# A first MLP product in float32 or as three float32r products of split factors

## The diff under test

In both layers of block 1, the first product of groups 1 to 3 is made of float32r factors. VectorE rounds `w1` to `w1_high` during the attention (at step N - 4) and the tokens of a group to `hT_high` (after the gate of chunk 1 of the group before). GpSimd subtracts, which gives `w1_low` and `hT_low`. TensorE adds up high x high, low x high and high x low in PSUM, three float32r matmuls where there was one in float32; the last chunk takes 128 columns in place of 85. `turn_h` and `out_ht` of the next group move from behind chunk 1 to behind chunk 0. Group 0, and block 2, keep the float32 product. The new tiles lie in the room of `v`.

```diff
@@ -40,6 +40,9 @@
 CH = [(0, 128), (128, 128), (256, HID - 256)]
 NC_ = len(CH)
 QK_SCALE = 8.0
+W1_ROOM = HID + CH[-1][0] + 128
+W1_PARTS = ((0, 2 * HID, 0), (2 * HID, W1_ROOM, 0))
+PART_TILES = 4
 
 
 CORES = 8
@@ -253,7 +256,15 @@
 
 
         qk = sb("qk", [P, N, 2 * INNER])
-        v = sb("v", [P, N + 1, HEADS, DH])
+        with ExitStack() as inner:
+            v = inner.enter_context(nc.sbuf_tensor(f"v_{which}", [P, N + 1, HEADS, DH], F32))
+        if which == 0:
+            sb("v_first", [P, INNER])
+            w1_parts = sb("w1_parts", [P, 2, W1_ROOM], F32R)
+            hT_parts = sb("hT_parts", [P, 2, 2, G * P], F32R)
+            sb("v_rest", [P, N * INNER - 2 * W1_ROOM - 4 * G * P])
+        else:
+            sb("v_all", [P, (N + 1) * INNER])
         mask = sb("mask", [P, N, P], BF16)
         ss = sb("ss", [P, N, 2 * HEADS])
         nrm = sb("nrm", [P, 2, 2 * HEADS, 2])
@@ -309,6 +320,9 @@
             late = qk[:, :, :].rearrange("p i n -> p (i n)")[:, N * 2 * INNER - mlp_size:]
         else:
             late = sb("late", [P, mlp_size])[:, :]
+        if which == 0:
+            w1_high, w1_low = w1_parts[:, 0], w1_parts[:, 1]
+            hT_high, hT_low = hT_parts[:, 0], hT_parts[:, 1]
         hT = late[:, 0:N * P]
         hid = late[:, N * P:][:, :2 * NC_ * W].rearrange("p (s c t) -> p s c t", s=2, c=NC_)
         gel = late[:, N * P + 2 * NC_ * W:][:, :2 * W].rearrange("p (s t) -> p s t", s=2)
@@ -516,9 +530,20 @@
 
                 if which == 0:
                     pool.wait_ge(S["rot"], TILE_BASE[L + 1])
+                    pool.wait_ge(S["w1_high"], 2 * (l + 1))
+                    for a, b, c in W1_PARTS:
+                        nc.gpsimd.tensor_tensor(w1_low[:, a:b], w1[:, c:c + b - a], w1_high[:, a:b].bitcast(F32),
+                                                ALU.subtract).then_inc(S["w1_low"], 1)
+                    pool.wait_ge(S["w1_low"], 2 * (l + 1))
                 pool.wait_ge(S["tk"], TILE_BASE[L + 1])
                 pool.wait_ge(S["tq"], TILE_BASE[L + 1])
                 nc.gpsimd.memset(hid[64:P, :, NC_ - 1, :], 1.0).then_inc(S["hid_ones"], 1)
+                if which == 0:
+                    pool.wait_ge(S["hid_ones"], L + 1)
+                    for g in range(1, NGR):
+                        pool.wait_ge(S["h_high"], (NGR - 1) * l + g)
+                        nc.gpsimd.tensor_tensor(hT_low[:, g % 2], hT[:, W * g:W * (g + 1)],
+                                                hT_high[:, g % 2].bitcast(F32), ALU.subtract).then_inc(S["h_low"], 1)
 
         @block.vector
         def _(dve):
@@ -702,6 +727,12 @@
                     if which == 1 and s == -1:
                         maxima(0, 0)
                         maxima(0, 1)
+                    if which == 0 and s == N - 4:
+                        dve.wait_ge(S["w_mlp"], 208 * (L + 1))
+                        dve.wait_ge(S["tk"], TILE_BASE[L] + PART_TILES)
+                        dve.wait_ge(S["tq"], TILE_BASE[L] + PART_TILES)
+                        for a, b, c in W1_PARTS:
+                            nc.vector.tensor_copy(w1_high[:, a:b], w1[:, c:c + b - a]).then_inc(S["w1_high"], 1)
                     if which == 0 and s == 0:
                         maxima(1, 0)
                         maxima(1, 1)
@@ -806,6 +837,10 @@
                         nc.vector.scalar_tensor_tensor(
                             out=hid[0:hc, g % 2, c, :], in0=ps[0:hc, 2 * (u % 2), 0:W], scalar=b1[0:hc, c:c + 1],
                             in1=gel[0:hc, u % 2, :], op0=ALU.add, op1=ALU.mult).then_inc(S["gate"], 1)
+                        if which == 0 and c == 1 and g + 1 < NGR:
+                            dve.wait_ge(S["hT"], 2 * (GROUP_BASE[L] + g + 2))
+                            nc.vector.tensor_copy(hT_high[:, (g + 1) % 2], hT[:, W * (g + 1):W * (g + 2)]
+                                                  ).then_inc(S["h_high"], 1)
                     if g == 0 and NP == 2:
                         half_rstd(1)
                     if g >= 1:
@@ -988,7 +1023,7 @@
                         past(act, S["gate"], NC_ * GROUP_BASE[L] + u - 1)
                         nc.scalar.activation(gel[0:hc, u % 2, :], ps[0:hc, 2 * (u % 2) + 1, 0:W], ACT.Gelu,
                                              bias=b1[0:hc, NC_ + c:NC_ + c + 1]).then_inc(S["gelu"], 1)
-                        if c == 1 and g + 1 < NGR:
+                        if c == 0 and g + 1 < NGR:
                             out_ht(g + 1)
                 if which == 0 and l + 1 == DEPTH:
                     K.bring_table(nc, ACT.Sqrt)
@@ -1286,12 +1321,23 @@
                     for c, (h0, hc) in enumerate(CH):
                         u = NC_ * g + c
                         past(pe, S["gate"], NC_ * GROUP_BASE[L] + u - 1)
-                        for half in range(2):
-                            mm = nc.tensor.matmul(ps[0:hc, 2 * (u % 2) + half, 0:W],
-                                                  w1[:, half * HID + h0:half * HID + h0 + hc],
-                                                  hT[:, W * g:W * (g + 1)], start=True, stop=True)
+                        if which == 0 and g > 0:
+                            if c == 0:
+                                pe.wait_ge(S["w1_low"], 2 * (l + 1))
+                                pe.wait_ge(S["h_low"], (NGR - 1) * l + g)
+                            products = ((w1_high, hT_high), (w1_low, hT_high), (w1_high, hT_low))
+                            for half in range(2):
+                                cols = slice(half * HID + h0, half * HID + h0 + P)
+                                for k, (weights, values) in enumerate(products):
+                                    mm = nc.tensor.matmul(ps[:, 2 * (u % 2) + half, 0:W], weights[:, cols],
+                                                          values[:, g % 2], start=k == 0, stop=k == 2)
+                        else:
+                            for half in range(2):
+                                mm = nc.tensor.matmul(ps[0:hc, 2 * (u % 2) + half, 0:W],
+                                                      w1[:, half * HID + h0:half * HID + h0 + hc],
+                                                      hT[:, W * g:W * (g + 1)], start=True, stop=True)
                         mm.then_inc(S["w1_mm"], 1)
-                        if c == 1 and g + 1 < NGR:
+                        if c == 0 and g + 1 < NGR:
 
                             pe.wait_ge(S["y_attn"], TILE_BASE[L + 1])
                             turn_h(g + 1)
```

More of the change, by code:

```diff
@@ L1998 @@
 unit above q_mm cos_part sin_part o_norm to rot tq tk qt kt scores neg_max exps ptr pt pv row_sum ot wo_mm y_attn
-hid_ones h_first h_first_tp hT_first h_stat h_aggr h_var h_sd h_rstd h_norm h_tp hT w1_mm gelu gate w2_mm y_mlp
+hid_ones h_first h_first_tp hT_first h_stat h_aggr h_var h_sd h_rstd h_norm h_tp hT w1_mm gelu gate w2_mm y_mlp w1_high w1_low h_high h_low
 x_first x_in ident_in x_attn x_ffn stored ln_stat ln_aggr ln_var ln_sd ln_rstd ln_y ln_y_pool
```

## The computation

```python
def _layer(x, wqkv, qs, ksc, wo, lg, lb, w1, b1, w2, b2):
    h = shift_token(x)
    q, k, v = jnp.split(h @ wqkv, 3, axis=-1)
    ...
    x = x + local_attention(q, k, v) @ wo
    h = shift_token(x)
    mu = h.mean(-1, keepdims=True)
    var = h.var(-1, keepdims=True)
    h = (h - mu) / jnp.sqrt(var + 1e-05) * lg + lb
    h = h @ w1 + b1                      # (tokens x 128) @ (128 x 682)
    a, g = jnp.split(h, 2, axis=-1)
    h = a * jax.nn.gelu(g, approximate=False)
    return x + h @ w2 + b2

x = x + 0.5 * ffn(layernorm(x))          # block 1, two layers
x = x + causal_attention(layernorm(x))
x = x + 0.5 * ffn(layernorm(x))          # block 2, same weights
```

## Baseline

| what | value |
|---|---|
| time, median of 3 runs | 742.79 us (725.39, 742.79, 743.35) |
| the profiled execution's own time | 727.34 us |
| its span on the slowest core | 725.6 us |
| busy in the span: PE, DVE, ACT, POOL | 658.4 (91%), 491.6 (68%), 485.3 (67%), 198.5 us (27%) |
| MLP of block 1, layer 0: stretch 172.52 to 204.50 us | PE busy 31.02, DVE 17.58, ACT 13.23, POOL 9.86 us; PE clock 1.00 |
| MLP of block 1, layer 1: stretch 365.01 to 397.06 us | PE busy 31.00, DVE 20.69, ACT 13.23, POOL 0.00 us; PE clock 1.00 |

### One profiled run, no edit

How to read it: one execution, slowest core, us unless ns; L and a number is a source line. 1 busy time by engine, 2 the same in 40 slices (tenths; PEclk the granted TensorE clock), 3 DMA queues, 4 the chain that set the end, 5 groups by cost and what they waited for, 6 DMA issues and landing times. The chain is left out here.

```text
span 725.6 us, 15965 instructions; the slowest of 8 cores (721.3 to 725.6 us)
## 1 busy us (share of the span) xinstructions
PE 658.4 (91%) x5911; PEld 455.8 (63%) x5911; DVE 491.6 (68%) x1108; ACT 485.3 (67%) x1292; POOL 198.5 (27%) x144
## 2 busy tenths in 40 slices
PE   2998899999989989999999898999999898888786
PEld 1435688885654468888756875655655556566474
DVE  2897988646549978884656899887868402733733
ACT  1878798985458877999743277566656784574672
POOL 0798654100319724330000323000000000730700
PEclk9999999999999999999999999999999999999999
DMA  4702323333010032333100330000000000041210
GB/s 108 229 1 59 89 81 95 93 105 135 0 30 0 1 89 83 95 90 89 31 1 1 81 91 0 1 1 1 1 1 1 1 1 1 11 126 24 57 53 12
DMA packets 27309, 35.74 MB, mean 49 GB/s; under 512 B 8456, under 2 KB 15840, under 8 KB 26592
## 3 DMA queue, kind: packets, MB, share of 16 engines
q1 hardware_dynamic: 27232, 34.71, 16.8%
HBM read 14.58 MB, written 0.20 MB: 20 GB/s over the span
## 5 line engine op out<-in xcount | busy, mean ns | idle before, releaser
L1633 DVE TENSOR_REDUCE c_mparts<-c_ps 128x1 f32<-128x512 f32 (+2 forms) x192 | 115.0, 650 | 22.7 <-PE c_ps L1852 14.7
L1754 ACT ACTIVATE c_ks<-c_ps 128x768 f32<-128x768 f32 (+2 forms) x128 | 94.2, 772 | 47.9 <-PE c_ps L1874 38.8
L927 ACT ACTIVATE sS<-ps,mx 128x128 f32<-128x128 f32 x304 | 106.7, 377 | 27.7 <-DVE mx L609 27.6
L485 POOL TENSOR_TENSOR ta<-qk,rc 128x1024 f32<-128x1024 f32 x32 | 75.5, 2358 | 93.2 <-DVE tb L348 76.7
L609 DVE TENSOR_REDUCE mx<-ps 128x4 f32<-128x512 f32 x76 | 48.9, 685 | 64.6 <-PE ps L1090 64.6
L1028 PE MATMUL ps<-wqkv,sS 128*128 128x512 f32 x152 | 73.5, 611 | 7.7 <-DMA qks<-in_k_scale 6.1
L1852 PE MATMUL c_ps<-c_kT,c_qmT 128*128 128x512 f32 (+2 forms) x192 | 76.2, 428 | 1.9 <-ACT c_kT L1694 0.7
L1874 PE MATMUL c_ps<-c_qT,c_kT 128*128 128x384 f32 (+2 forms) x256 | 69.0, 358 | 3.9 <-ACT c_ks L1754 1.9
L927 ACT ACTIVATION_READ_ACCUMULATOR sS<-ps,mx 128x1 f32 x304 | 65.9, 217 | 0.0
L1874 PEld LDWEIGHTS c_ps<-c_qT,c_kT 128*128 128x128 f32 x256 | 45.2, 190 | 20.6 <-ACT c_ks L1754 16.6
L1028 PEld LDWEIGHTS ps<-wqkv,sS 128*128 128x128 f32 x152 | 27.1, 193 | 45.0 <-issue 37.6
(11 more groups left out here) (195 smaller groups left out, 1486.4 us busy)
## 6 DMA issues: line engine op xcount, KB each, us to landing
vs<-v SPq DMA_DIRECT2D x38, 256.0 KB, 2.4
ve<-v SPq DMA_DIRECT2D x76, 128.0 KB, 2.4
wqkv<-in_wqkv SPq DMA_DIRECT2D x4, 768.0 KB, 4.8
rc<-in_rope_cc SPq DMA_DIRECT2D x2, 1024.0 KB, 11.3
rs<-in_rope_s SPq DMA_DIRECT2D x2, 1024.0 KB, 14.0
w<-in_w SPq DMA_DIRECT2D x4, 341.0 KB
x_tok<-in_x SPq DMA_DIRECT2D x4, 256.0 KB, 11.8
ta<-in_local_mask SPq DMA_DIRECT2D x1, 1024.0 KB, 6.6
```

The lines of the kernel that those rows point to most:

```text
L485: nc.gpsimd.tensor_tensor(by_head(ta[:, i % 2]), by_head(qk[:, i]), rc[:, i].rearrange("p z a d -> p z (a d)").rearrange("p z (o d) -> p z ...
L927: nc.scalar.activation(prob[:, p, s, :], ps[:, 2 + z, j * P:(j + 1) * P], ACT.Exp, bias=mx[:, p, s:s + 1], accum_out=rsum[:, p, s:s + 1]). ...
L1633: nc.vector.tensor_reduce(mparts[:, n % 2, HG * j + h, part:part + 1], ps[:, MAX_BANK[unit], 0:width], AX_X, ALU.max).then_inc(S["c_max"], 1)
L1754: nc.scalar.activation(pr[:, step % 4, 2 * pair:2 * pair + 2, off:], ps[:, room:room + 2, off:QW], ACT.Exp, scale=float(D2) ** -0.5).then_ ...
```

## On the chip

Change in run time: +2.0%.

The changed kernel is slower: the ratio of its time to the time before is 1.0202, with a 95% interval of 1.0172 to 1.0232. It took 740.33 to 740.77 us where the kernel before took 725.39 to 727.34 us. In some executions of either kernel the cores of one die run at a lower clock and take some per cent longer; the times and ratios here are of the other executions, the stages are of dies at their usual clock, and the medians of all executions are 763.91 and 734.59 us. The profiled execution after is one of 740.54 us, with a span of 738.8 us on core 4, the slowest.

The account below looks back on a forecast made before the run. The prediction took TensorE to bound the MLP stages before the change, but not after it. Net losses of 2 us in layer 0 and about 4 us in layer 1, +6 us on 727.34 us, gave 733 us, range 725 to 749 us.

Parts of the forecast that it names:

- TensorE sets the pace, 31.02 of 31.98 us busy, and stops setting it: Block 1's MLP stage, layer 0: TensorE is the limit before the change, but waits on other engines after it.
- Each chunk saves 0.34 us, 18 chunks save 6 us: First product, both layers: six float32r matmuls take about 1.4 us against about 1.72 us; 6 us if TensorE stayed the limit.
- The increment of 0.23 us between a lone record and two: TensorE's float32r matmuls: one takes 0.48 us, two take 0.71 us, so each next one was costed at 0.23 us.
- The hand-over of `hT_low` leaves 1.9 us idle at each group change: Three group changes per layer: a 3.3 us chain through VectorE and GpSimd, covered only by chunk 2's 1.4 us.
- `turn_h` behind chunk 0 exposes 1 us in group 0, 1 us more in group 2 of layer 0 and nearly 3 us in layer 1: The moved transposes wait for VectorE's gate, additions and normalization; in layer 1 VectorE also updates x.
- Stepped through the groups, layer 0 loses 2 us net and layer 1 about 4 us: Net of waits and savings over both MLP stages of block 1: +6 us.
- The clock falling in the new idle gaps would add several us: TensorE's clock in the new gaps of the MLP stages: a possible extra loss of several us.
- The preparation of the split weights costs nothing, and the table scaling still ends before its first use: Making `w1_high` and `w1_low` uses slack engines in the attention; scaling, delayed to about 212 us, ends before use at 218 us.

## Review

### Why the prediction was wrong

The prediction was 733 us (725 to 749 us), 6 us above the profiled 727.34 us, within 2%. The measured time, 740.5 us, lies in that range, but the loss is about 14.7 us (1.0202 of 727 us), more than twice the forecast, and just at the edge of 2%. The direction was right, and so were the waits that it named. What failed is the sum: it took off 2.6 us of waiting per layer without a reason, and it put the fall of the clock at nothing.

The main cause is that TensorE now waits twice at the changes of group in these two stages, where it hardly waited before (31.02 of 31.98 us busy in layer 0). It waits for the hand-over of the split tokens through VectorE and GpSimd, 5.6 us of gaps in layer 0. And it waits for VectorE's normalization: the change puts the next group's transposes (`turn_h`) behind chunk 0 in place of chunk 1, and VectorE has the last gate and the additions of the group before ahead of the normalization, while the second product and two chunks stand behind the transposes. Less what the products save, the waits cost 4.48 us in layer 0 and 5.90 us in layer 1 at full clock, about 10 of the 14.7 us; the rest is a lower clock behind the gaps.

The two waits lie beside each other, so taking one away brings out the other. With the new order alone, and all products in float32, the kernel took 741.7 us in one execution, and layer 0's stage went from 31.98 to 36.62 us at full clock; the hand-over on top of it added only 1.80 us. With the normalization moved ahead of those additions and nothing else changed, this stage came back to 32.75 us and the kernel to 1.0029 (1.0016 to 1.0042) of the time before. With the float32r products and the hand-over's gaps alone removed, layer 0 went only from 36.42 to 34.81 us, as the wait for the normalization came out behind them. With both the rounding and the normalization moved forward, the stages took 31.77 and 34.61 us, against 31.98 and 34.76 us before, and the kernel 726.18 us in one execution. No run had the normalization early and the hand-over late, so what the hand-over costs alone isn't shown.

Point by point:

- "TensorE sets the pace, 31.02 of 31.98 us busy, and stops setting it": right. With the gaps filled with idle transposes, which keeps the clock at 1.00, the stages took 36.46 and 40.66 us in place of 31.98 and 34.76 us.
- "Each chunk saves 0.34 us, 18 chunks save 6 us": the sign was right, the size too large. Twelve float32r records took 3.04 us and eight float32 records 3.60 us, so 0.28 us per chunk, and with the waits as they are 1.96 us of each layer came out (the same kernel with float32 products took 38.42 us in layer 0, with float32r products 36.46 us). The increment of 0.23 us between a lone record and two was too small a measure: twelve in a row ran at about 0.24 us each ((3.04 - 0.16) / 12, with 0.16 us for the filling, which four float32 records show as 1.88 us against 1.72 us in a row). The Trainium skill ("FP8 and Floating Point Precision", section "TensorE Precision Notes") says that a true FP32 matmul makes four passes through the array, one for each pair of high and low parts; the trace agrees in kind, as three explicit products of the four take less time, 3.04 against 3.60 us.
- "The hand-over of `hT_low` leaves 1.9 us idle at each group change": measured as 1.71, 1.94 and 1.93 us in layer 0, with the cast at 0.42 us (0.45 us was estimated) and the subtraction at 1.27 to 1.29 us. The size of the wait was right. But it isn't what removing it gives back, since the wait for VectorE lies beside most of it. Taking its gaps away (the cast behind chunk 0's gate) gave 1.6 us of that stage and left the kernel at 1.0132 of the time before.
- "`turn_h` behind chunk 0 exposes 1 us in group 0, 1 us more in group 2 of layer 0 and nearly 3 us in layer 1": about right beside the hand-over. In group 0 the order costs 0.77 us (all that is left of it once the normalization is early). In the changed kernel at full clock the transposes were held 0.20 and 0.68 us in groups 1 and 2 of layer 0, and 2.22 us in group 2 of layer 1. What this hides is that the same wait is much longer when the hand-over isn't there to cover it: the order alone costs 4.64 us of layer 0, not 2.
- "Stepped through the groups, layer 0 loses 2 us net and layer 1 about 4 us": this step failed. Its own terms add up to more: three gaps of 1.9 us, 1 and 1 us for `turn_h`, less nine chunks of 0.34 us, make 4.6 us in layer 0; with 3 and 1 us for `turn_h` they make 6.6 us in layer 1, so 11.2 us in all. The prediction names no overlap that would take these to 2 and 4 us. Measured at full clock: 4.48 and 5.90 us, 10.4 us in place of 6.
- "The clock falling in the new idle gaps would add several us": named, but left out of the sum, which is the second step that failed. Layer 0 took 36.42 us on cores that kept 1.00 and 38.95 us on one at 0.91; layer 1 took 40.66 us with the gaps filled and 44.1 us at 0.88. With the gaps filled the whole kernel came to 1.0137 of the time before in place of 1.0202: the difference, 0.0065 of 727 us, puts the clock's part at about 4.7 us of the 14.7 us (anything from 1 to 9 us by the ends of the two intervals), and the waits, less the products' saving, at the other 10 us.
- "The preparation of the split weights costs nothing, and the table scaling still ends before its first use": right. The stretch between the stages took 158.87 us before and 159.1 us after on the same core, and the scaling ended at 211.6 us on that core, 12.2 us before GpSimd first read the tables.

The fall of the clock was read in the windows as 0.50 for 4 us, that is 1.2 GHz, behind gaps of no more than 1.95 us. The Trainium skill ("TensorE: Matmul & The Clock Gate", section "A second HAM failure mode: psum-queue depth-cycling") tells of a kernel whose TensorE idles briefly but often between groups of matmuls and swings between the two levels; the trace agrees in kind, with three such gaps per layer and windows at 1.00 and at 0.50.

### What to carry to other kernels

A wait on one engine's hand-over may be covered by another chain that ends at nearly the same time, so before an edit is costed, step through all engines' queues in their program order, not only through the new hand-over. When an instruction is moved forward on a full engine to serve a new need, ask first what its own inputs wait for, and who stands behind it: here the producer (VectorE's normalization) had to move forward with the consumer, which returned 3.9 us of a 4.6 us loss in one stage. And where TensorE is full, gaps of 1 to 2 us can cost clock as well as time: with the order alone, layer 0 took 38.25 us on the cores whose clock fell and 36.62 us on the others, behind a gap of 1.2 us. So put the fall of the clock into the sum and not into a side remark. Last, add the terms up once more: here they gave 11 us, and the forecast said 6.

### What was not expected of the hardware

The same program, with the same gaps, had different clocks on different cores of one execution: in layer 0 the changed kernel stayed at 1.00 on cores 0, 5 and 7, fell to 0.95 on cores 1 and 6 and to 0.91 on cores 2, 3 and 4, and the stage took 36.4 to 36.5, 37.3 to 37.4 and 39.0 us. With the gaps filled, all eight took 36.44 to 36.47 us. Why one core falls and another doesn't is open. The hand-over's first gap of a layer, 1.68 to 1.71 us, was followed by a fall on none of the eight cores (the next second product took its 2.85 us everywhere); behind the second and third gap, 1.92 to 1.96 us, the clock fell on some.
